# A graph network's last layer: the maximum over incoming edges, taken over quarters of a group with 32 nodes by four heads on the partitions

## The diff under test

The new path `l3_max_narrow` is taken when each quarter of every group (256 edges that follow each other) spans fewer than 32 nodes and the earlier condition on groups holds. The partitions hold 32 nodes by 4 heads; two passes cover 8 heads. One matmul of 256 columns covers both the scores (24 rows of the operand) and the mask (32 further rows). VectorE reduces 1,024 columns as four quarters of 256. The result is spread by a mask, folded by four small matmuls to 8 heads by 32 nodes, and merged by VectorE into an SBUF table of 8 heads by all nodes, at an offset that it loads into a register. At the end 26 transposes turn the table. The stage `windows`, at the kernel's start, finds minimum and maximum of each quarter and stores the destinations relative to their quarter's minimum. The loads of indices, the gathers and the copy into `x_edge` keep their form; the old paths remain in the program.

```diff
--- before.py
+++ after.py
@@ -30,6 +30,7 @@
 MID = N // 2
 BLOCKS = -(-(N + 1) // P)
 CH = 2
+QUARTS, NARROW = 4, 32
 assert NG % 2 == 0 and NB % CH == 0
 
 
@@ -94,15 +95,15 @@
         self.engines["tensor"] = program
 
 
-def either(k, t, windowed, general):
+def either(k, t, windowed, general, narrow=None):
 
 
     paths = []
-    for way in (windowed, general):
+    for way in (windowed, general) + ((narrow,) if narrow else ()):
         with ExitStack() as ctx:
             paths.append(way(k, t, ctx).engines)
 
-    def run(eng, name):
+    def wide(eng, name):
         flag = eng.value_load(t.flag[0:1, 0:1], min_val=0, max_val=1)
         with eng.If(flag == 1):
             if name in paths[0]:
@@ -110,6 +111,17 @@
         with eng.Else():
             if name in paths[1]:
                 paths[1][name](eng)
+
+    def run(eng, name):
+        if narrow is None:
+            wide(eng, name)
+            return
+        flag = eng.value_load(t.flag3[0:1, 0:1], min_val=0, max_val=1)
+        with eng.If(flag == 1):
+            if name in paths[2]:
+                paths[2][name](eng)
+        with eng.Else():
+            wide(eng, name)
 
     with k.nc.Block() as block:
         @block.sync
@@ -265,15 +277,18 @@
     nc, ins = k.nc, k.ins
     loaded, spans_ready, stored, dve_step = k.sem("win_loaded"), k.sem("win_spans"), k.sem("win_stored"), k.sem("win_dve")
     rows_ready = k.sem("win_rows")
-    ends_d = k.dram("win_ends_d", [NGL, 2])
+    ENDS = 2 + 2 * QUARTS
+    ends_d = k.dram("win_ends_d", [NGL, ENDS])
     with ExitStack() as ctx:
         nodes = k.sb("win_nodes", [NGL, GROUP], I32, ctx)
         nodes_f = k.sb("win_nodes_f", [NGL, GROUP], F32, ctx)
         srcs = k.sb("win_srcs", [NGL, GROUP], I32, ctx)
         rel16 = k.sb("win_rel16", [NGL, GROUP], F16, ctx)
         src16 = k.sb("win_src16", [NGL, GROUP], F16, ctx)
-        ends = k.sb("win_ends", [NGL, 2], F32, ctx)
-        all_ends = k.sb("win_all_ends", [P, NGL, 2], F32, ctx)
+        rel4 = k.sb("win_rel4", [NGL, GROUP], F16, ctx)
+        ends = k.sb("win_ends", [NGL, ENDS], F32, ctx)
+        all_ends = k.sb("win_all_ends", [P, NGL, ENDS], F32, ctx)
+        span4 = k.sb("win_span4", [P, NGL, QUARTS], F32, ctx)
         dst = k.sb("win_dst", [P, NGL, TILES], I32, ctx)
         span = k.sb("win_span", [P, NGL], F32, ctx)
         widest = k.sb("win_widest", [P, 1], F32, ctx)
@@ -300,7 +315,8 @@
             sp.wait_ge(rows_ready, 1)
             sp.dma_start(t.dst_rel[:, :], rel16[:]).then_inc(stored, 16)
             sp.dma_start(t.src_row[:, :], src16[:]).then_inc(stored, 16)
-            sp.wait_ge(stored, 48)
+            sp.dma_start(t.dst_rel4[:, :], rel4[:]).then_inc(stored, 16)
+            sp.wait_ge(stored, 64)
 
         @block.vector
         def _(dve):
@@ -309,7 +325,13 @@
             step(dve, dve.tensor_copy(nodes_f[:], nodes[:]))
             step(dve, dve.tensor_reduce(ends[:, 0:1], nodes_f[:], AX.X, ALU.min))
             step(dve, dve.tensor_reduce(ends[:, 1:2], nodes_f[:], AX.X, ALU.max))
+            quarters = nodes_f[:].rearrange("g (u q r) -> g q u r", u=TILES, q=QUARTS)
+            step(dve, dve.tensor_reduce(ends[:, 2:2 + QUARTS], quarters, AX.XY, ALU.min))
+            step(dve, dve.tensor_reduce(ends[:, 2 + QUARTS:ENDS], quarters, AX.XY, ALU.max))
             dve.sem_inc(spans_ready, 1)
+            for n in range(QUARTS):
+                step(dve, dve.tensor_scalar(rel4[:].rearrange("g (u q r) -> g q u r", u=TILES, q=QUARTS)[:, n],
+                                            quarters[:, n], ends[:, 2 + n:3 + n], None, ALU.subtract))
             step(dve, dve.tensor_scalar(rel16[:], nodes_f[:], ends[:, 0:1], None, ALU.subtract))
             step(dve, dve.tensor_copy(nodes_f[:], srcs[:]))
             step(dve, dve.tensor_scalar(src16[:], nodes_f[:], -float(MID), None, ALU.add))
@@ -324,6 +346,12 @@
             step(dve, dve.tensor_reduce(widest[:], span[:], AX.X, ALU.max))
             step(dve, dve.tensor_scalar(t.flag[:], widest[:], float(P), None, ALU.is_lt))
             step(dve, dve.tensor_copy(t.base[:], lo))
+            lo4 = all_ends[:, :, 2:2 + QUARTS]
+            step(dve, dve.tensor_copy(t.base4[:], lo4))
+            step(dve, dve.tensor_tensor(span4[:], all_ends[:, :, 2 + QUARTS:ENDS], lo4, ALU.subtract))
+            step(dve, dve.tensor_reduce(widest[:], span4[:], AX.XY, ALU.max))
+            step(dve, dve.tensor_scalar(t.flag3[:], widest[:], float(NARROW), None, ALU.is_lt))
+            step(dve, dve.tensor_tensor(t.flag3[:], t.flag3[:], t.flag[:], ALU.mult))
             step(dve, dve.tensor_scalar(part[:], t.spill[:], -float(SPILL), None, ALU.add))
             step(dve, dve.tensor_scalar(t.node[:], lo, part[:, 0:1], None, ALU.add))
             step(dve, dve.tensor_tensor(t.rel[:], dst[:], over(lo.unsqueeze(2), [P, NGL, TILES]), ALU.subtract))
...
@@ -2507,6 +2537,222 @@
     return block
 
 
+def l3_max_narrow(k, t, ctx):
+    nc, ins = k.nc, k.ins
+    loaded, tick, sp_tick = k.sems("n_loaded", 2), k.sem("n_tick"), k.sem("n_sp_tick")
+    gathered, kept, split_done = k.sems("n_gathered", 2), k.sems("n_kept", 2), k.sems("n_split", 2)
+    neq_done, turned, copied, mm_done, red_done = (
+        k.sem("n_neq"), k.sem("n_turned"), k.sem("n_copied"), k.sem("n_mm"), k.sem("n_red"))
+    spread_done, placed, merged, top_turned, top_copied = (
+        k.sem("n_spread"), k.sem("n_placed"), k.sem("n_merged"), k.sem("n_top_turned"), k.sem("n_top_copied"))
+    filled, consts, dve_step = k.sem("n_filled"), k.sem("n_consts"), k.sem("n_step")
+    LOADS = 2
+    W = D + HEADS
+    PARTS = 3
+    K = PARTS * HEADS
+    PASSES = 2
+    HP = HEADS // PASSES
+    R = QUARTS * NARROW // HP
+    assert HP * NARROW == P and GROUP // QUARTS == TILES * R
+    idx = [k.sb(f"n_idx{b}", [P, TILES], I32, ctx) for b in range(2)]
+    row = [k.sb(f"n_row{b}", [P, GROUP], F16, ctx) for b in range(2)]
+    ident = k.sb("n_ident", [P, P], BF16, ctx)
+    lane_neg = k.sb("n_lane_neg", [P, 1], F32, ctx)
+    pick_f = k.sb("n_pick_f", [K, HEADS], F32, ctx)
+    pick = k.sb("n_pick", [P, PASSES, HP, NARROW], BF16, ctx)
+    own, fold = k.sb("n_own", [P, HP], F32, ctx), k.sb("n_fold", [P, NARROW], F32, ctx)
+    xg = [k.sb(f"n_xg{b}", [P, TILES, W], F32, ctx) for b in range(2)]
+    rest = k.sb("n_rest", [P, 2, TILES, HEADS], F32, ctx)
+    parts = [k.sb(f"n_parts{b}", [P, TILES, PARTS, HEADS], BF16, ctx) for b in range(2)]
+    mv = [k.sb(f"n_mv{b}", [P, GROUP], BF16, ctx) for b in range(2)]
+    red = k.sb("n_red", [P, PASSES, QUARTS], F32, ctx)
+    spread = k.sb("n_spread", [P, QUARTS, PASSES, HP], F32, ctx)
+    top = k.sb("n_top", [HEADS, NT], F32, ctx)
+    p_turn = k.ps("n_turn", ctx, (K, GROUP), BF16)
+    ps = [k.ps(f"n_ps{n}", ctx, (P, QUARTS, GROUP // QUARTS)) for n in range(PASSES)]
+    p_put, p_top = k.ps("n_put", ctx), k.ps("n_ptop", ctx)
+    block = Path()
+    idx_d = ins["src_idx"].rearrange("(g p u) -> g p u", p=P, u=TILES)
+
+    @block.sync
+    def _(sp):
+        def load(g, b):
+            sp.dma_start(idx[b][:], idx_d[g]).then_inc(loaded[b], 16)
+            sp.dma_start(row[b][NARROW:2 * NARROW], t.dst_rel4[bass.ds(g, 1), :].rearrange("g n -> (g n)").partition_broadcast(
+                NARROW)).then_inc(loaded[b], 16)
+
+        load(0, 0)
+        load(1, 1)
+        sp.dma_start(pick_f[:], ins["pick"]).then_inc(filled, 16)
+        for hp in range(HP):
+            sp.dma_start(fold[hp * NARROW:(hp + 1) * NARROW], ins["ident"][0:NARROW, 0:NARROW]).then_inc(filled, 16)
+        for u in range(QUAD):
+            sp.dma_start(rows_of(t.l3_max[u]), blank(t.lowest, HEADS)).then_inc(filled, 16)
+        with sp.Fori(0, NITER) as i:
+            for b in range(2):
+                sp.wait_ge(gathered[b], (i + 1) * (16 * TILES))
+                waited(sp, sp_tick)
+                sp.wait_ge(neq_done, i * 2 + (b + 1))
+                waited(sp, sp_tick)
+                load(i * 2 + (b + 2), b)
+        for b in range(2):
+            sp.wait_ge(loaded[b], 16 * LOADS * (NITER + 1))
+        sp.wait_ge(filled, 16 * (QUAD + HP + 1))
+
+    @block.gpsimd
+    def _(pool):
+        def gather(b):
+            for u in range(TILES):
+                pool.indirect_dma_start(
+                    out=xg[b][:, u, :], out_offset=None, in_=t.x3[:],
+                    in_offset=bass.IndirectOffsetOnAxis(ap=idx[b][:, u:u + 1], axis=0)).then_inc(gathered[b], 16)
+
+        for b in range(2):
+            pool.wait_ge(loaded[b], 16 * LOADS)
+            gather(b)
+        with pool.Fori(0, NITER) as i:
+            for b in range(2):
+                pool.wait_ge(loaded[b], (i + 2) * (16 * LOADS))
+                pool.wait_ge(split_done[b], i + 1)
+                pool.wait_ge(kept[b], i + 1)
+                waited(pool, tick)
+                gather(b)
+        for b in range(2):
+            pool.wait_ge(gathered[b], 16 * TILES * (NITER + 1))
+
+    @block.vector
+    def _(dve):
```

(134 more changed lines are left out.)

## What the kernel has to compute

```python
a_src = jnp.einsum('nhc,hc->nh', xp, att_src)
a_dst = jnp.einsum('nhc,hc->nh', xp, att_dst)
alpha = jax.nn.leaky_relu(a_src[src] + a_dst[dst], NEG_SLOPE)
m = jax.ops.segment_max(alpha, dst, num_segments=n)
ea = jnp.exp(alpha - m[dst])
...
```

## Where the time went without the edit

| | before |
|---|---|
| median of 3 runs | 3626.63 us (3625.43 to 3627.26) |
| profiled execution | 3628.44 us, span 3626.8 us |
| VectorE (DVE) busy | 2927.4 us, 81% |
| TensorE (PE) busy | 2585.6 us, 71% |
| GpSimd (POOL) busy | 2145.2 us, 59% |
| ScalarE (ACT) busy | 1461.3 us, 40% |
| granted TensorE clock, mean | 0.871 of full speed |

### One profiled run, no edit

How to read it: one execution, slowest core, us unless ns; L and a number is a source line. 1 busy time by engine, 2 the same in 40 slices (tenths; PEclk the granted TensorE clock), 3 DMA queues, 4 the chain that set the end, 5 groups by cost and what they waited for, 6 DMA issues and landing times. The chain is left out here.

```text
span 3626.8 us, 95805 instructions
## 1 busy us (share of the span) xinstructions
PE 2585.6 (71%) x32310; PEld 1800.4 (50%) x32362; DVE 2927.4 (81%) x5064; ACT 1461.3 (40%) x3255; POOL 2145.2 (59%) x2075
## 2 busy tenths in 40 slices
PE   2688788878608787878884499962878877388644
PEld 2577777777604444444442489861222222177532
DVE  2499999999739999999996599962999999588633
ACT  0366666666504444444443122211555555111011
POOL 0188888888816777777774488861666666211100
PEclk9999999999957878888777699985999999699855
DMA  3444554454441111111113755552222222444400
GB/s 45 95 66 63 68 68 61 68 69 64 56 73 26 27 25 28 26 28 27 27 25 33 78 80 85 80 72 34 63 62 62 67 63 63 85 82 85 102 0 6
DMA packets 408479, 202.61 MB, mean 56 GB/s; under 512 B 321512, under 2 KB 357320, under 8 KB 408404
## 3 DMA queue, kind: packets, MB, share of 16 engines
q1 hardware_dynamic: 281060, 152.84, 18.4%
q0 software_dynamic: 127376, 49.28, 17.0%
HBM read 160.62 MB, written 41.33 MB: 56 GB/s over the span
## 5 line engine op out<-in xcount | busy, mean ns | idle before, releaser
L711 POOL DMA_INDIRECT l_src<-w_rows_s,w_to x416 | 702.7, 1689 | 162.2 <-issue 120.3
L725 DVE TENSOR_SCALAR w_oh<-w_row_s,node_id 128x1024 bf16<-128x1024 f16 x1325 | 565.0, 492 | 11.7 <-DMA w_emb<-in_embU 11.7
L2398 POOL DMA_INDIRECT m_xg<-t_x,m_idx x432 | 407.8, 944 | 273.3 <-DMA m_row<-in_dst_idx 149.2
L858 PE MATMUL w_p_g<-h2p,w_oh 128*128 128x96 bf16 x10600 | 490.0, 207 | 106.0 <-DVE w_oh L725 106.0
L1648 PE MATMUL w_pg<-w_wa,w_featT 64*128 64x384 f32 x1680 | 469.0, 660 | 133.0 <-DVE w_prod L1515 128.1
L858 PEld LDWEIGHTS w_p_g<-h2p,w_oh 128*128 128x128 bf16 x10600 | 465.5, 99 | 138.3 <-DVE w_oh L725 121.5
L1401 POOL DMA_INDIRECT w_xg<-t_x,w_idx x432 | 417.2, 966 | 160.8 <-issue 152.9
L2448 DVE TENSOR_REDUCE m_red<-m_ps 128x1 f32<-128x1024 f32 x416 | 494.3, 1219 | 15.0 <-issue 9.6
L1515 DVE TENSOR_TENSOR w_prod<-w_pg,hid 128x768 f32<-128x768 f32 x416 | 394.5, 948 | 22.1 <-PE w_pg L1648 22.1
L1943 POOL DMA_INDIRECT l_src<-w_rows,w_to x156 | 335.3, 2149 | 90.8 <-ACT w_rows L2018 43.3
L1524 DVE TENSOR_REDUCE w_out<-w_prod 128x48 f32<-128x768 f32 x416 | 383.5, 943 | 0.0
(11 more groups left out here) (305 smaller groups left out, 4077.1 us busy)
## 6 DMA issues: line engine op xcount, KB each, us to landing
m_row<-in_dst_idx SPq DMA_DIRECT2D x55, 512.0 KB
w_row_s<-src_row SPq DMA_DIRECT2D x108, 256.0 KB
w_row_d<-dst_rel SPq DMA_DIRECT2D x108, 256.0 KB
w_row<-dst_rel SPq DMA_DIRECT2D x108, 256.0 KB
w_feat<-in_edge_feat SPq DMA_DIRECT2D x54, 128.0 KB
w_xg<-t_x,w_idx POOLq DMA_INDIRECT x432, 2.4
m_xg<-t_x,m_idx POOLq DMA_INDIRECT x432
l_dst<-w_rows POOLq DMA_DIRECT2D x52, 132.0 KB, 3.5
```

The lines of the kernel that those rows point to most:

```text
L711: pool.indirect_dma_start(out=t.l0_src[n][:], out_offset=bass.IndirectOffsetOnAxis(ap=to[b][:, u:u + 1], axis=0), in_=rows_s[b][:, u, :], ...
L725: ins_ = dve.tensor_scalar(oh[c][:, j, :], row_s[b][:], t.node_id[:, c * BC + j:c * BC + j + 1], None, ALU.is_equal)
L858: mm = pe.matmul(p_g[b][:, u, :], oh[c][:, j, u * P:(u + 1) * P], t.h2p[:, c * BC + j].rearrange("p a d -> p (a d)"), start=False, stop=False)
L2398: pool.indirect_dma_start(out=xg[b][:, u, :], out_offset=None, in_=t.x3[:], in_offset=bass.IndirectOffsetOnAxis(ap=idx[b][:, u:u + 1], axi ...
```

## Measured

Change in run time: -1.3%.

| | before | after |
|---|---|---|
| median of 3 runs | 3626.63 us | 3579.49 us (3574.72 to 3582.23) |
| ratio to before, 95% interval | | 0.9869 [0.9846, 0.9891] |
| profiled execution, span | 3628.44 us, 3626.8 us | 3582.23 us, 3580.6 us |
| VectorE busy | 2927.4 us | 2614.4 us |
| TensorE busy | 2585.6 us | 2316.8 us |

What follows compares the result with a forecast made beforehand. GpSimd's gathers were expected to become the bound at 10.0 to 10.1 us a group. Saving 57 us, less 6 us for preparation and some 3 us for transposes, left 48 us: 3580 us, 8 times in 10 between 3560 and 3604.

Steps and rivals of the forecast that it cites:

- That GpSimd's gathers become the bound, and most of what VectorE saves turns into idle time: Last layer's maximum stage: unchanged gathers on GpSimd set the pace, so most of VectorE's saving becomes idle time.
- 10.0 to 10.1 us a group after the change: Last layer's maximum stage: GpSimd's pace for each group of 1,024 edges once it is the bound, 10.0 to 10.1 us.
- A saving of 1.1 us for each of 52 groups, 57 us: Last layer's maximum stage: about 1.1 us less for each of 52 groups, saving 57 us before the added costs.
- A loop of some 7 us from one reduction over split, transposes, copy and matmuls to the next: Maximum stage, VectorE's side: reduction through split, transposes, ScalarE copy and matmuls to next reduction, by estimate some 7 us.
- The slower ending that the prediction named: Maximum stage: register loads over 1 us each and queueing make a group 12 us, kernel about 3680 us; slower given 0.05.
- 6 us for the preparation of the quarters: Stage that prepares the windows: two quarter reductions and a dozen small steps, hidden by nothing, add 6 us by estimate.
- 3 us net for the 26 transposes of the table at the end: End of the maximum stage: the 26 transposes add some 3 us net, by estimate.
- The sum: Whole kernel: the 57 us saving, less 6 us and some 3 us of added costs, leaves 48 us.

## Afterwards

### Why the prediction was right

The main cause of the measured 47 us: before, VectorE's eight reductions a group set the pace of the maximum stage, 10.99 us for each group of 1,024 edges; after, GpSimd's eight gathers do, 10.09 us, and 51 times the difference is 45.6 us. Both bounds were shown by halving the gathers. In the kernel before that left 10.96 us a group, with VectorE busy for 383 of 400 us; in the kernel after it brought the pace down to 9.73 us and the time from 3579.5 to 3551.7 us. Leaving out the four register loads that VectorE makes for a group, 0.82 us each, left the kernel after at 3578.0 us, 10.11 us a group. Both edits together let the pace fall far, to 7.09 us a group, and the time to 3413.7 us (one execution).

Point by point:

- **That GpSimd's gathers become the bound, and most of what VectorE saves turns into idle time.** Right. VectorE's busy time fell by 313 us, the kernel's by 47 us.
- **10.0 to 10.1 us a group after the change.** Right: 10.09 us. Eight gathers of 0.944 us with 0.30 us ahead of each start 9.98 to 9.99 us apart from group to group in the trace; three pauses of GpSimd, told of below, add 1.7 us each, 0.10 us a group.
- **A saving of 1.1 us for each of 52 groups, 57 us.** Too large by 11 us. The pace before was read as 11.18 us from one pair of merges; over 51 groups it was 10.99 us, close to the 10.97 us that the prediction had itself worked out from the gathers after 2900 us. That is 0.9 us a group.
- **A loop of some 7 us from one reduction over split, transposes, copy and matmuls to the next, on VectorE's side.** Wrong, and the most dangerous step, as it would have left 3 us of slack where there were 0.36 us. The loop took 9.73 us. Four register loads on VectorE, which the prediction left without a price, cost about 0.82 us each; with them left out and the gathers halved the loop was 7.09 us and the kernel took 3413.7 us. So they add 2.64 us a group to the loop, less than 4 x 0.82 us, since part of them runs while TensorE works on the next group: without them VectorE waited 0.97 us for TensorE after the last merge. The slower ending that the prediction named, with loads of over 1 us each and 12 us a group, pointed at the right cost but overstated it; by estimate from the 0.36 us, 0.1 us more for each load would have made VectorE the bound again.
- **6 us for the preparation of the quarters.** It cost 2.0 us. VectorE's added steps do take about 5.5 us, but it had waited 3.33 us there for the broadcast of the groups' ends, and now arrives later than that.
- **3 us net for the 26 transposes of the table at the end.** Wrong in its reason, though that part of the time did grow, by 3.7 us from the last merge on. The transposes and the copy behind them ran for 3.4 us, from 3066.39 to 3069.75 us, and the next stage's first load came at 3078.98 us, long after them. It followed the last gather by 12.1 us, as it had by 12.4 us in the kernel before. The last merge now came 0.8 us ahead of the last gather's end, where it had come 2.3 us behind it; these 3.0 us are most of the 3.7 us, and no cost of the transposes.
- **Not foreseen:** the first group was done 6.4 us sooner after the stage's first load. The load's row is smaller, so the first gather started 2.67 us after that load instead of 5.65 us, and two short reductions take the place of eight.

The sum was 48 us, the measured difference 47 us. The forecast of the new bound was right in its mechanism; the closeness of the number is in part luck. The pace gave 11 us less than was counted, and 4 us from the preparation and 6 us at the stage's start made up for it. And that the gathers were the bound at all hung on 0.36 us a group.

The Trainium skill, page "Perfetto Trace Analysis", section "What "DMA-bound" means", names the DMA sequencer as one bound of its own, seen where the issuing engine's track is solid with DMA slices, whose length is the making of descriptors and not the movement of data. The trace agrees as to the bound: from 2600 to 3000 us the DMA engines were 16% busy, and but for its pauses GpSimd issued gathers with 0.30 us between them. What the 0.94 us of a gather are spent on, no run here shows.

### What to carry to other kernels

When one engine's work is cut, first price the next bound, and with it every instruction of the new loop that has no row yet: here four register loads of 0.82 us made a loop that was taken for 7 us one of 9.73 us, 0.36 us short of the gathers. Read a pace over many repetitions, not from one pair: one pair of merges gave 11.18 us here and 51 groups 10.99 us, which over the stage is 10 us of saving that never was. And where removing a cost brings nothing (1.5 us), remove it together with its suspected twin before it is called free: the two together brought 166 us.

### What the runs showed of the hardware

In this stage GpSimd pauses about 2 us, for nothing that the profile shows, once in 112 gathers. The timeline of GpSimd in the kernel after:

```profile
2665.61 0.94 POOL L2611 DMA_INDIRECT n_xg<-t_x,n_idx  x1 [2.00 <-issue]
...
2807.11 0.94 POOL L2611 DMA_INDIRECT n_xg<-t_x,n_idx  x1 [2.04 <-issue]
...
2948.61 0.94 POOL L2611 DMA_INDIRECT n_xg<-t_x,n_idx  x1 [1.96 <-issue]
```

They are 141.5 us apart, 14 groups of 8 gathers, and stand ahead of the stage's 114th, 226th and 338th gather. In the kernel before they stood ahead of the same gathers, at 2676.19, 2829.68 and 2983.49 us, 153.6 us apart. With half of the gathers the 114th belonged to the stage's 27th group instead of its 15th, and the pause stood ahead of it again, at 2771.93 us in the kernel after and at 2802.34 us in the kernel before. So in this stage the pause goes by the number of gathers, and neither by time nor by groups. It is what lifts the pace from 9.98 to 10.1 us a group. The 112 is no number for every loop: in an earlier stage with the same count of gathers (line 1429 of the kernel after) three waits of 1.68 us, at 1430.69, 1614.06 and 1795.69 us, came 88 gathers apart. What GpSimd does in the pause stays open.

The granted clock of TensorE from 2600 to 3000 us was 0.50 of full speed (1.2 GHz) in the kernel after, and 1.00 (2.4 GHz) in the kernel before. TensorE had been busy for 319.68 of these 400 us, and was now busy for 130.45 us. The eight transposes of a group took 1.03 us instead of 0.62 us. As long as the gathers set the pace this costs nothing; the loop of 9.73 us on VectorE's side, measured with half of the gathers at a granted clock of 0.50, contains it.

A register load on VectorE cost 0.82 us (1.02 us from one merge to the next, 0.20 us without it). The Trainium skill, page "DMA: Bandwidth & Descriptors", section "Latency and other measured facts", gives about 600 ns as the floor of a `tensor_load`. If the load of a register from a tensor is meant, the trace agrees: the 0.82 us lie above that floor.

The stage ends by its last gathers, which nobody uses: there are 432 gathers, 54 groups for 52. In all six kernels the next stage's first load came 12.1 to 13.4 us after the end of the last gather, whatever VectorE did: its last step ended between 2.9 and 12.8 us ahead of that load. In the kernel after it was 12.1 us after the last gather (3066.87 to 3078.98 us) and 9.2 us after VectorE's last step; with half of the gathers 13.4 us (3036.47 to 3049.84 us) and 2.9 us. What fills the 12 to 13 us, no run shows. What the stage would take without the two spare groups was not tried; by estimate from the 9.2 us and the 2.9 us it is some 6 us less.
